# Splitting every unit of the first group into high and low parts, in a new order of units

**Trace summary.** One profiled execution on the slowest core, in us unless ns is written; L12 is line 12 of the kernel. 1 busy time (PEld: TensorE's weight loads), 2 busy tenths in 40 slices (PEclk: granted clock), 3 DMA queues, 4 the chain that ended last, 5 costly groups with the idle time before them and its releaser, 6 DMA issues.

```text
span 706.4 us, 7734 instructions
## 1 busy us (share of the span) xinstructions
PE 702.6 (99%) x3085; PEld 577.4 (82%) x3085; DVE 610.3 (86%) x315; ACT 280.9 (40%) x177; POOL 0.2 (0%) x4
## 2 busy tenths in 40 slices
PE   9999999999999999999999999999999999999998
PEld 5888888888888888888888888888888888888886
DVE  6999999989888888888988889888898988888851
ACT  4544444334433343344334433443334334433431
POOL 0000000000000000000000000000000000000000
PEclk9999999999999999999999999999999999999999
DMA  9920202021020200202002020020100201000003
GB/s 342 372 90 30 90 23 72 25 83 35 30 89 0 89 30 30 89 0 89 30 30 89 13 76 30 30 89 30 59 30 30 89 30 59 30 30 0 1 1 119
DMA packets 11816, 44.16 MB, mean 63 GB/s; under 512 B 1440, under 2 KB 1696, under 8 KB 9888
## 3 DMA queue, kind: packets, MB, share of 16 engines
q1 hardware_dynamic: 10944, 42.60, 17.2%
q10 hardware_dynamic: 864, 1.44, 0.6%
HBM read 41.94 MB, written 2.10 MB: 62 GB/s over the span
## 4 chain that ended last, share of the span: by engine, by line
PE 99%; ACT 0%; issue 0%
PE acc L411 97%; PE acc L497 2%; PE acc L443 1%; ACT x_rot L282 0%
## 5 line engine op out<-in xcount | busy, mean ns | idle before, releaser
L225 ACT CAST zh<-z 128x2048 fp32r<-128x2048 f32 x120 | 229.9, 1916 | 381.7 <-PE acc L411 348.8
L302 DVE TENSOR_TENSOR zl<-z,zh 128x2048 fp32r<-128x2048 f32 x120 | 275.1, 2292 | 72.4 <-ACT zh L225 72.4
L294 DVE TENSOR_TENSOR z<-x_rot 128x2048 f32<-128x2048 f32 x120 | 274.6, 2288 | 0.0
L411 PE MATMUL acc<-zh,wh 128*128 128x512 f32 x994 | 266.5, 389 | 0.0
L411 PE MATMUL acc<-zh,wl 128*128 128x512 f32 x994 | 266.1, 389 | 0.0
L411 PE MATMUL acc<-zl,wh 128*128 128x512 f32 x994 | 246.9, 389 | 0.0
L411 PEld LDWEIGHTS acc<-zh,wh 128*128 128x128 f32 x994 | 186.4, 188 | 39.4 <-issue 0.7
L411 PEld LDWEIGHTS acc<-zh,wl 128*128 128x128 f32 x994 | 186.6, 188 | 38.7
L411 PEld LDWEIGHTS acc<-zl,wh 128*128 128x128 f32 x994 | 186.6, 188 | 38.7
L329 DVE TENSOR_TENSOR wl<-w_raw,wh 128x1024 fp32r<-128x1024 f32 (+1 forms) x34 | 39.4, 1159 | 0.0
L216 ACT CAST wh<-w_raw 128x1024 fp32r<-128x1024 f32 (+1 forms) x34 | 34.0, 999 | 4.4 <-DMA w_raw<-w_first 4.4
(11 more groups left out here) (9 smaller groups left out, 14.9 us busy)
## 6 DMA issues: line engine op xcount, KB each, us to landing
x_rot<-x_rows SPq DMA_DIRECT2D x15, 1024.0 KB, 4.8
w_raw<-w_pieces SPq DMA_DIRECT2D x30, 512.0 KB, 3.3
x_rot<-x_halves SPq DMA_DIRECT2D x13, 512.0 KB, 11.7
x_rot<-x_quarters SPq DMA_DIRECT2D x9, 256.0 KB, 5.3
w_raw<-w_first SPq DMA_DIRECT2D x4, 256.0 KB, 5.4
out_t<-x_rot ACTq DMA_DIRECT2D x4, 256.0 KB, 2.5
out_t<-x_rot SPq DMA_DIRECT2D x3, 256.0 KB, 2.5
x_rot<-x_quarters ACTq DMA_DIRECT2D x1, 256.0 KB, 3.6
```

Of the source, the lines that this page charges most:

```text
L225: nc.scalar.copy(zh[:, j % RING, :], z[:, j % RING, :]).then_inc(zh_ready, 1)
L294: nc.vector.tensor_tensor(z[:, j % RING, :], x0_rot[:, slot, :], x_rot[:, j, :], ALU.mult).then_inc(z_ready, 1)
L302: nc.vector.tensor_tensor(zl[:, j % RING, :], z[:, j % RING, :], zh[:, j % RING, :].bitcast(f32), ALU.subtract).then_inc(zl_ready, 1)
L411: return nc.tensor.matmul(acc[:, h, cols(n)], wj, zz[:, j % RING, cols(n)], start=start, stop=stop)
```

**Timings so far.**

| what | value |
|---|---|
| median of 3 runs | 708.65 us |
| the profiled execution | 708.21 us, span 706.4 us |
| TensorE busy | 702.6 us (99%) |
| VectorE busy | 610.3 us (86%) |
| ScalarE busy | 280.9 us (40%) |
| chain that ended last | PE 99%: L411 97%, L497 2%, L443 1% |
| granted TensorE clock | 1.00 in every stretch asked for |
| DMA, 12 to 30 us | 404 to 417 GB/s |

**Computes.**

```python
# x0, x: (2048, 128) fp32; W: (256, 128, 128) fp32; b: (256,) fp32
outer = x0[:, :, None] * x[:, None, :]
out = jnp.einsum('bfp,ofp->bo', outer, W) + b
return out[:, :, None]          # (2048, 256, 1)
```

**Modification.** No unit is multiplied whole any more. The eight quarter units are ordered by pairs of chunks: chunks 0 and 1 in the first quarter, then in the second, then chunks 2 and 3 in the same way. The second unit's x is issued by ScalarE's queue, and the second pair of W behind the fifth unit's x. ScalarE rounds all units, and VectorE's list has a subtraction for each.

```diff
-UNITS = ([(j, 0, NB) for j in range(PIECE)]
-         + [(j, NB, HALF) for j in range(PIECE)]
+UNITS = ([(j, first, first + NB) for pair in (0, 2) for first in (0, NB) for j in (pair, pair + 1)]
          + [(j, 0, HALF) for j in range(PIECE, CHUNKS)]
...
-    return u - PIECE + 1 if UNITS[u][0] >= PIECE else 0
+    j, first, last = UNITS[u]
+    if j < PIECE:
+        return 0
+    return 1 + max(v for v, (i, a, b) in enumerate(UNITS[:u]) if i % RING == j % RING and a < last and first < b)
...
-                if u > 0:
+                if u >= PAIR:
                     load_unit(sync, x_rot[:, j, first:last], x_quarters, x_halves, u)
                 if u == 0:
                     load_first_w(sync, 0)
-                if u == 2:
+                if u == PIECE:
                     load_first_w(sync, 1)
...
-            sync.wait_ge(chunk_multiplied, WHOLE)
...
-            load_unit(act, x_rot[:, 0, 0:NB], x_quarters, x_halves, 0)
+            for u in range(PAIR):
+                load_unit(act, x_rot[:, u, 0:NB], x_quarters, x_halves, u)
             round_pair(0)
-            round_pair(1)
-            for u in range(WHOLE, len(UNITS)):
+            for u in range(len(UNITS)):
                 round_unit(u)
+                if u == PIECE:
+                    round_pair(1)
...
                 if slot_free(u):
-                    if u < 2 * PIECE + WHOLE:
-
-                        dve.wait_ge(chunk_multiplied, u - 2 * PIECE + 1)
-                    dve.wait_ge(zl_ready, slot_free(u) - WHOLE)
+                    dve.wait_ge(zl_ready, slot_free(u))
...
             unit_product(0)
+            pair_rest(0)
             unit_product(1)
+            unit_rest(0)
             unit_product(2)
-            pair_rest(0)
+            unit_rest(1)
             unit_product(3)
+            unit_product(4)
+            unit_rest(2)
+            unit_rest(3)
+            unit_product(5)
             pair_rest(1)
-            unit_product(4)
-            unit_product(5)
-            unit_rest(3)
             unit_product(6)
             unit_rest(4)
             unit_product(7)
+            unit_rest(5)
             unit_product(8)
-            unit_rest(5)
+            unit_rest(6)
             pair_rest(2)
-            unit_rest(6)
             unit_product(9)
...
-            for u in range(WHOLE):
-                whole(u)
-
-            for u in range(WHOLE, len(UNITS)):
+
+            high_wh(0)
+            high_wl(0)
+            low(0)
+            high_wh(1)
+            high_wl(1)
+            high_wh(2)
+            low(1)
+            high_wl(2)
+            for u in range(3, len(UNITS)):
                 high_wh(u)
-                if u - 2 >= WHOLE:
+                if u > 3:
                     low(u - 2)
                 high_wl(u)
```

More of the change, by code:

```diff
@@ L50 @@
 PAIRS = CHUNKS // PAIR
-WHOLE = 3
 FIRST_PIECE_DONE = 4 * PIECE
@@ L63, in steps_done @@
     return len(UNITS) + (g - 1) * CHUNKS + j + 1
-def rounds_done(g, j):
-    return steps_done(g, j) - WHOLE
 def splits_ready(g, j):
@@ L290, in outer_product @@
             def outer_product(g, j, slot):
-                dve.wait_ge(zl_ready, rounds_done(g, j - RING))
+                dve.wait_ge(zl_ready, steps_done(g, j - RING))
                 nc.vector.tensor_tensor(z[:, j % RING, :], x0_rot[:, slot, :], x_rot[:, j, :],
@@ L297, in z_rest @@
             def z_rest(g, j):
-                dve.wait_ge(zh_ready, rounds_done(g, j))
+                dve.wait_ge(zh_ready, steps_done(g, j))
                 dve.wait_ge(chunk_multiplied, steps_done(g, j - RING))
@@ L319, in unit_rest @@
                 j, first, last = UNITS[u]
-                dve.wait_ge(zh_ready, u + 1 - WHOLE)
+                dve.wait_ge(zh_ready, u + 1)
                 if slot_free(u):
@@ L414, in passes @@
             def passes(j, blocks, count, start=False):
-                pe.wait_ge(zh_ready, count - WHOLE)
+                pe.wait_ge(zh_ready, count)
                 for n in blocks:
@@ L426, in passes @@
                     product(wh, zh, j, 1, n)
-                pe.wait_ge(zl_ready, count - WHOLE)
+                pe.wait_ge(zl_ready, count)
                 for h in (1, 0):
@@ L452, in unit_pass @@
                 return done
[L454 to L458, removed]
             def high_wh(u):
-                pe.wait_ge(zh_ready, u + 1 - WHOLE)
-                if u in (WHOLE, PIECE, 2 * PIECE, 2 * PIECE + 2):
+                pe.wait_ge(zh_ready, u + 1)
+                if u in (0, PIECE, 2 * PIECE, 2 * PIECE + 2):
                     pe.wait_ge(wh_ready, UNITS[u][0] // PAIR + 1)
@@ L471, in low @@
             def low(u):
-                pe.wait_ge(zl_ready, u + 1 - WHOLE)
+                pe.wait_ge(zl_ready, u + 1)
                 unit_pass(wh, zl, u).then_inc(chunk_multiplied, 1)
-            for u in range(WHOLE):
-                whole(u)
-            for u in range(WHOLE, len(UNITS)):
+            high_wh(0)
[7 more added lines that the diff above has]
+            for u in range(3, len(UNITS)):
                 high_wh(u)
-                if u - 2 >= WHOLE:
+                if u > 3:
                     low(u - 2)
@@ L498, in last_product @@
                                         stop=stop, skip_group_check=first == MIDDLE)
-            pe.wait_ge(zl_ready, rounds_done(GROUPS - 1, CHUNKS - 1))
+            pe.wait_ge(zl_ready, steps_done(GROUPS - 1, CHUNKS - 1))
             for i, part in enumerate(parts):
```

**Estimate beforehand.** TensorE was taken to set the end, busy for 99% of the span. The terms -1.2 + 1.0 + 0.4 + 0.4 = +0.6 us on 708.65 us gave 709.3 us, between 708.2 and 710.9 us.

**After the run.** Run time stayed within half a per cent, up by 0.22%.

The changed kernel takes 710.01 us (median of 14 runs, 709.56 to 710.57), the kernel before 708.43 us (median of 14, 707.88 to 708.95). The ratio is 1.0022, with a 95% interval of 1.0015 to 1.0029: slower by 1.6 us. The profiled execution took 709.56 us, the quickest of the changed kernel's runs, with a span of 707.7 us against 706.4 us.

A forecast was written before the change was run, and what follows sets the result against it.

The forecast's parts named there:

- likeliest case: Whole kernel: time within 0.2% of the kernel before, given 70%.
- the side that had been given 25%: Whole kernel: slower by over 0.2%, given 25%.
- Saves 1.2 us of TensorE, and the start is 1.0 us later: Kernel start: split matmuls take 4.1 instead of 5.28 us; TensorE starts at about 6.1 instead of 5.07 us.
- The second x shares the first transfers with W, 0.4 us: First loads: the second x shares the first transfers with W, adding 0.4 us.
- VectorE's three subtractions, mostly taken up by its idle time, leave holes of 0.4 us: First units: 2.0 us more VectorE work, perhaps 1.5 us taken by idle time; TensorE holes of about 0.4 us.
- The hole keeps TensorE at half pace until about 10 us: Behind warm-up: a hole of about 1 us makes some 12 matmuls cost 0.2 us more each; about 711.5 us.

**Why the prediction was right in its range and wrong in its likeliest case.**

The prediction was 709.3 us, between 708.2 and 710.9 us, with 70% for no change beyond 0.2%. The kernel took 710.01 us against 708.43 us before, 1.0022 times (1.0015 to 1.0029): inside the range, but most likely just over the 0.2%, on the side that had been given 25%.

**The main cause: two delays at the start of the kernel, of like size.** The change makes a hole: TensorE stands still for 1.39 us between its ten warm-up matmuls on constants and its first real matmul. Behind it TensorE keeps its slow pace, 0.43 instead of 0.23 us for a matmul; 14 warm-up matmuls instead of ten give back 0.75 us. And VectorE, with three more subtractions, supplies the first units late, which costs 0.77 us once the pace is right. Two settings, each varied alone, show it (medians in us; the kernel before took 708.28 to 708.44 us beside them; ratios are of means):

| | 10 warm-up matmuls, as in the change | 14, which fill most of the hole |
|---|---|---|
| three added subtractions in place | 710.01 (the change), ratio to before 1.0022 | 709.26, ratio 1.0014 |
| cut to one column each (low part of three units left out) | 709.77, ratio 1.0013 | 708.49, ratio 1.0000 |

Filling the hole gives back 0.75 us, and cutting the subtractions as well another 0.77 us; together 1.52 of the 1.58 us. (By the ratios to the kernel before beside each it is 0.6 and 1.0 us; the intervals, some 0.0007 to 0.0009 to either side, don't tell the two shares apart.) The two overlap: without the subtractions the hole costs 709.77 - 708.49 = 1.28 us, and with the hole left as it is, cutting the subtractions gives back only 710.01 - 709.77 = 0.24 us (0.6 us by the ratios, which three quick runs among the 11 pull down), since a slow TensorE spends some of its time while it would have waited for VectorE anyway. In the changed kernel's own trace, of its quickest execution, TensorE has no wait for VectorE behind its first real matmul.

**"Saves 1.2 us of TensorE, and the start is 1.0 us later."** Right in kind, the saving too small. The start went from 5.07 to 6.60 us: 0.59 us of that because W landed later, and 0.94 us for the rounding of W and z, forecast as 1.0 us. With 14 warm-up matmuls and the subtractions cut, the start was as late (6.62 us) and the kernel took 708.49 us against 708.44 us before, so the cheaper split matmuls pay for nearly all of it: from the first real matmul to the tenth unit's pass it is 12.48 us in that run's trace and 13.87 us in the kernel before, 1.39 us less. The 1.2 us counted the whole fp32 units only up to 10.35 us, the listed start of the first two split matmuls; the next row shows that these two stand for 0.85 us, where two elsewhere take 0.46 us, so some 0.4 us were left out:

```profile
11.20 0.63 PE L411 MATMUL acc<-zh,wl 128*128 128x512 f32 x2
```

**"The second x shares the first transfers with W, 0.4 us."** Right in kind. The first W was ready for rounding 0.59 us later in the profiled execution, at 5.41 instead of 4.82 us; with that x put behind W on the other queue it was ready at 5.07 us, 0.34 us of it back. What made the other 0.25 us isn't shown.

**"VectorE's three subtractions, mostly taken up by its idle time, leave holes of 0.4 us."** This term was too small: 0.77 us with the pace right (and 0.24 us with it slow). The idle time that was counted on was not to be had: in the changed kernel VectorE stands for 1.10 us until the first W is rounded, ahead of the first subtraction, and has hardly a pause after it. With the pace right, the start of the last stage then follows VectorE's third product one to one: with the second x on SyncE's queue it is 680.06 us from one to the other with 10 warm-up matmuls and 680.03 us with 12, though the products were 0.61 us apart (8.19 and 7.58 us) and W came at the same time within 0.04 us.

**"The hole keeps TensorE at half pace until about 10 us" was named as the way to slower and left out of the sum.** This is the term that the sum lacked. It happens: in the changed kernel the first matmuls start 0.43 us apart until about 9.3 us and 0.23 us after it. In the profiled execution the granted clock is listed as 1.00 throughout, so there the pace is read from starts; 512 columns in 0.43 us are the lower of the engine's two levels, 1.2 GHz. The mean granted clock listed for each run bears it out in others: it is 0.997 or 0.998 in eight of the changed kernel's 14 runs and in six of the eight slower runs with the subtractions cut and 10 warm-up matmuls, and 0.999 or 1.00 in every other run that lists one. (0.2 to 0.3% of 709 us is 1.4 to 2.1 us.) The price named with it, some 12 matmuls and 711.5 us, was too high: about seven were slow, seven times 0.2 us is 1.4 us, close to the 1.28 us measured without VectorE's waits, and 0.75 us with them. The Trainium skill, "TensorE: Matmul & The Clock Gate", section "Part 1: The HAM clock gate", says that the array starts at 1.2 GHz and goes to 2.4 GHz when busy, and gives 426.7 ns between starts of matmuls of 512 columns at the lower level; the traces agree, with 0.43 us for warm-up and split matmuls alike. That the measured time still fell within the range owes something to its width: the sum went 1.0 us too low, with the pace left out and VectorE's term about half its size, and the saving put too small the other way.

**The price is not the same in every execution.** With the kernel before and 7 instead of 10 warm-up matmuls, which makes a like hole and changes nothing else, six of 11 runs took 707.71 to 708.25 us and five 709.43 to 710.23 us. With 10 warm-up matmuls and the subtractions cut, eight of 11 took 709.66 to 710.10 us and three 708.20 to 708.36 us. No trace of the five or of the three was taken.

**What to carry to other kernels.**

When a first matmul is made to wait for more steps, try more warm-up work ahead of it: here four more constant matmuls gave back 0.75 us, about half of what this change lost. Read TensorE's pace from the starts of equal matmuls, not from its busy share or the clock listed for a stretch, before calling a start-up stage free of waits. And add up the engine that supplies the first tiles from the landing of its last input, for here the idle time ahead of that landing took none of the added work.

**What was not expected of the hardware.**

- The moment at which the pace rises differs between executions of like programs: ten warm-up matmuls took 4.42 us in the changed kernel, and 3.78 us in a run that differed only in a load's queue; 14 took 6.08 us in the changed kernel and 5.28 us with its subtractions cut. The Trainium skill, "TensorE: Matmul & The Clock Gate", says in the section "Part 1: The HAM clock gate" that the number of slow matmuls differs from run to run; these rows agree.
- A hole of 1.70 us behind the 3.78 us of warm-up left the risen pace as it was (the matmuls after it started 0.23 to 0.29 us apart), while a hole of 1.39 us behind a warm-up that was slow to its end was followed by slow ones. That makes no rule: in the kernel before with seven warm-up matmuls, 0.43 us apart to the last, the traced execution came out of a hole of 1.13 us no slower than the kernel before without one. What decides it isn't shown.
- Two kernels with such a hole show two groups of times, 1.5 to 1.7 us apart between their medians (708.2 to 708.4 and 709.7 to 710.1 us with the subtractions cut), so a median of few runs can fall in either.
